# Maxima of attention group 1 moved into the last feed-forward units, and the products of the group loop regrouped

### Which function is being tuned?

```python
# x: (16, 512, 128); 16 heads of 8; 32 experts of width 64, top 8, one shared expert
xn = layernorm(x)
q, k, v = heads(xn @ Wq.T + bq), heads(xn @ Wk.T + bk), heads(xn @ Wv.T + bv)
scores = q @ k.T / sqrt(8) + alibi            # slopes[h] * (key - query)
weights = softmax(where(causal, scores, -inf))
attn = merge(weights @ v) @ Wo.T + bo
ffn = sum over the chosen experts of w[e] * (silu(xn @ Wg[e].T) * (xn @ Wu[e].T)) @ Wd[e].T
ffn = ffn + the same for the shared expert, unweighted
return x + attn + ffn
```

### What does the change do?

The maxima of group 1 are computed in units 29 to 33, through the score banks like those of group 0. Between the seven downward products now stand eight scores of group 0 and three maxima of group 2. The first turn of the old loop is written out; in it the ACT copy of the feed-forward output comes behind the move of the maxima. In the loop the three value products of the previous group stand in one block and one product of the current group at its end (before: two and two); score steps 8 and 9 stand next to each other, and maxima step 1 is parted around the turns. POOL sets group 3's keys apart ahead of its first diagonals.

```diff
-        K_APART_AT, MAXIMA_AT, MAX_TURN_AT = ((21, 22), (25, 26), (28, 29)), (24, 25, 26, 27, 28), 30
+        K_APART_AT, MAXIMA_AT, MAX_TURN_AT = ((21, 22), (25, 26), (28, 29)), ((24, 25, 26, 27, 28), (29, 30, 31, 32, 33)), 30
+        EARLY = len(MAXIMA_AT)
...
-        BANK = [... projections] + [("max", r, i) for r in range(NM) for i in range(2)]
+        BANK = [... projections] + [("max", n, r, i) for n in range(EARLY) for r in range(NM) for i in range(2)]
...
@@ gpsimd
+                if n == 0:
+                    pool.wait_ge(max_split, 2)
+                    k_set_apart(APART - 1)
                 clear_diagonal(n, first)
                 clear_diagonal(n, second)
-                k_set_apart(n + APART - 1)
+                if n:
+                    k_set_apart(n + APART - 1)
@@ scalar
-                exponentials(n, 5)
+                for p in range(5, TURN_AT):
+                    exponentials(n, p)
+                move_maxima(n + 1)
                 if n == 0:
                     finish_ffn(1)
-                for p in range(6, TURN_AT):
-                    exponentials(n, p)
-                move_maxima(n + 1)
@@ vector
-            for r in range(4):
-                maximum(1, r)
-            for n in range(NG - 1):
+            maximum(1, NM - 1)
+            split_maxima(1)
+            for r in range(3):
+                maximum(2, r)
+            add_ffn(1)
+            maximum(2, 3)
+            for n in range(1, NG - 1):
                 maximum(n + 1, 4)
                 split_maxima(n + 1)
...
@@ tensor
             for at, k in enumerate(range(first_down, SOON)):
-                # maxima(1, 0..3) before at 1, 2, 4, 6; scores(0, 0..5) in pairs before at 2, 4, 6
+                if at == 0:
+                    scores(0, 0)
+                    scores(0, 1)
+                if at == 1:
+                    pe.wait_ge(gate_free, ALL_UNITS)
+                    pe.wait_ge(hidden_full, ALL_UNITS)
+                    maxima(2, 0, [1])
+                    scores(0, 2)
+                    maxima(2, 0, [0])
+                if at == 3:
+                    scores(0, 3)
+                    scores(0, 4)
+                    maxima(2, 1)
+                if at == 5:
+                    scores(0, 5)
+                    scores(0, 6)
+                if at == 6:
+                    scores(0, 7)
+                    maxima(2, 2)
                 down(k)
+            turn_maxima(1)
+            scores(0, 8)
+            maxima(2, 3, [1])
+            scores(0, 9)
+            maxima(2, 3, [0])
+            transpose_ffn(1)
+            scores(1, 0)
+            multiply(0, key_order(0)[0])
...
                 scores(n, 4)
+                multiply(n - 1, key_order(n - 1)[1])
                 multiply(n - 1, key_order(n - 1)[2])
                 multiply(n - 1, key_order(n - 1)[3])
...
                 turn_maxima(n + 1)
                 if ahead:
+                    maxima(ahead, 1, [1])
+                scores(n, 8)
+                scores(n, 9)
+                if ahead:
                     maxima(ahead, 2, [1])
-                scores(n, 8)
                     maxima(ahead, 2, [0])
-                scores(n, 9)
                 multiply(n, key_order(n)[0])
-                multiply(n, key_order(n)[1])
```

More of the change, by code:

```diff
@@ L226, in program @@
         max_ps = [quad[:, 2 * n:2 * n + 2, :] for n in range(2)]
+        LAST_FIRST = 1
         score_pair = outer.enter_context(nc.psum_tensor("score_pair", [P, 2, S], F32))
@@ L271, in program @@
         SPLIT_ATTENTION_AT, QK_AT, VALUES_AT, ROWS_AT = 7, ((9, 10), (19, 20)), (12, 14), (11, 12, 13, 14)
-        K_APART_AT, MAXIMA_AT, MAX_TURN_AT = ((21, 22), (25, 26), (28, 29)), (24, 25, 26, 27, 28), 30
+        K_APART_AT, MAXIMA_AT, MAX_TURN_AT = ((21, 22), (25, 26), (28, 29)), ((24, 25, 26, 27, 28), (29, 30, 31, 32, 33)), 30
+        EARLY = len(MAXIMA_AT)
         FIRST_MAXIMA_AT = 32
-        MAXIMA_BEFORE, SCORES_BEFORE = (1, 2, 4, 6), (2, 4, 6)
         NORMALISE_AT = 5
@@ L286, in program @@
         projections = [(QK_AT[b][w], w, ("kq"[w], b)) for b in range(B) for w in range(2)] + [(k, 2, ("values", b)) for b, k in enumerate(VALUES_AT)]
-        BANK = [use for _, _, use in sorted(projections)] + [("max", r, i) for r in range(NM) for i in range(2)]
+        BANK = [use for _, _, use in sorted(projections)] + [("max", n, r, i) for n in range(EARLY) for r in range(NM) for i in range(2)]
         RING = len(BANK)
@@ L912, in maximum @@
             def maximum(n, r):
-                if n == 0:
-                    dve.wait_ge(score_full, BANK_READY["max", r, 1])
+                if n < EARLY:
+                    dve.wait_ge(score_full, BANK_READY["max", n, r, 1])
                     ps, done, by = score_pair[:, :, :], score_free, 2
                 else:
-                    R = (n - 1) * NM + r
+                    R = (n - EARLY) * NM + r
                     for p in range(2):
                         dve.wait_ge(max_full[p], R + 1)
-                    ps, done, by = max_ps[R % 2], max_free, 1
+                    ps, done, by = max_ps[(R + LAST_FIRST) % 2], max_free, 1
                 out = parts[n % 2]
@@ L930, in split_maxima @@
                 out = parts[n % 2]
-                if n:
-                    dve.wait_ge(max_free, n * NM)
+                if n >= EARLY:
+                    dve.wait_ge(max_free, (n - EARLY + 1) * NM)
                 else:
-                    dve.wait_ge(score_free, BANK_READY["max", NM - 1, 1])
+                    dve.wait_ge(score_free, BANK_READY["max", n, NM - 1, 1])
                     dve.wait_ge(zeroed, 2)
@@ L1006, in _ @@
                     break
-                if k - 1 in MAXIMA_AT:
-                    maximum(0, MAXIMA_AT.index(k - 1))
-                if k - 1 == MAXIMA_AT[-1]:
+                for n in range(EARLY):
+                    if k - 1 in MAXIMA_AT[n]:
+                        maximum(n, MAXIMA_AT[n].index(k - 1))
+                if k - 1 == MAXIMA_AT[0][-1]:
                     split_maxima(0)
@@ L1032, in _ @@
                     maximum(n + 2, 0)
[L1033 to L1036, removed]
+                divide(n - 1)
                 if n + 2 < NG:
@@ L1067, in take_bank @@
                 if (at - RING) % 3 == 2 and 0 <= at - BANK.index(("score", NG - 1, 0)) < 3:
-                    pe.wait_ge(max_free, (NG - 1) * NM)
+                    pe.wait_ge(max_free, (NG - EARLY) * NM)
                 elif at == RING + 2:
@@ L1173, in late_down @@
                 if k == SOON and h == 0:
-                    pe.wait_ge(max_free, (NG - 1) * NM - 1)
+                    pe.wait_ge(max_free, (NG - EARLY) * NM - 1)
                 pe.wait_ge(weighted, weighted_before(k))
@@ L1215, in maxima @@
                 spans = [(qb, kb, end + 1, 0)] if qb == other else [(qb, kb, kb + 1, 0), (other, end, end + 1, 1)]
-                outs = {pair: (max_ps[R % 2][:, pair, :] if n else take_bank("max", r, pair)).rearrange("p (m i k) -> p m i k", m=PAIRED, i=2) for pair in pairs}
+                outs = {pair: (max_ps[(R + LAST_FIRST) % 2][:, pair, :] if n >= EARLY else take_bank("max", n, r, pair)).rearrange("p (m i k) -> p m i k", m=PAIRED, i=2) for pair in pairs}
                 for qb, first, past, at in spans:
@@ L1222, in maxima @@
                         if qb != past - 1:
-                            last.then_inc(max_full[pair] if n else score_full, 1)
+                            last.then_inc(max_full[pair] if n >= EARLY else score_full, 1)
                     if qb == past - 1:
@@ L1281, in multiply_half @@
                     if h:
-                        pe.wait_ge(max_free, n * NM)
+                        pe.wait_ge(max_free, (NG - EARLY) * NM)
                     else:
@@ L1357, in _ @@
                     transpose_weights()
[L1358 to L1362, removed]
+                for n in range(EARLY):
+                    if k in MAXIMA_AT[n]:
+                        if k == MAXIMA_AT[n][0]:
+                            pe.wait_ge(fixed_in, FIXED_LANDED)
+                            wait_rows(pe, n)
+                        maxima(n, MAXIMA_AT[n].index(k))
                 if k == MAX_TURN_AT:
@@ L1367, in _ @@
             for at, k in enumerate(range(first_down, SOON)):
-                if at == MAXIMA_BEFORE[0]:
+                if at == 0:
+                    scores(0, 0)
+                    scores(0, 1)
+                if at == 1:
                     pe.wait_ge(gate_free, ALL_UNITS)
                     pe.wait_ge(hidden_full, ALL_UNITS)
[L1371 to L1377, removed]
-                down(k)
+                    maxima(2, 0, [1])
[11 more added lines that the diff above has]
+                    maxima(2, 2)
+                down(k)
+            turn_maxima(1)
[6 more added lines that the diff above has]
+            multiply(0, key_order(0)[0])
             halves = iter([(k, h) for k in range(SOON, ALL_UNITS) for h in range(2)])
```

(32 more changed lines are left out.)

### What does the profiler show before the change?

How to read it: one execution, slowest core, us unless ns; L and a number is a source line. 1 busy time by engine, 2 the same in 40 slices (tenths; PEclk the granted TensorE clock), 3 DMA queues, 4 the chain that set the end, 5 groups by cost and what they waited for, 6 DMA issues and landing times.

```text
span 174.1 us, 3181 instructions; the slowest of 8 cores (171.1 to 174.1 us)
## 1 busy us (share of the span) xinstructions
PE 166.8 (96%) x1090; PEld 111.4 (64%) x1090; DVE 107.1 (62%) x219; ACT 99.3 (57%) x195; POOL 94.1 (54%) x114
## 2 busy tenths in 40 slices
PE   5999999999999899999999799999999999999993
PEld 2388887886865356665544447676666767668672
DVE  0789888799555444931454877898989886131001
ACT  3368846533654212350724558999999998755410
POOL 4257742690243799999601643777776726363100
PEclk9999999999999999999999969999999999999999
DMA  4899994387047599997765550000000000001002
GB/s 99 195 265 231 274 131 52 59 172 155 19 127 193 161 218 249 240 225 200 214 194 100 103 92 4 0 0 4 2 0 4 0 4 0 0 4 60 0 4 64
DMA packets 12409, 17.92 MB, mean 103 GB/s; under 512 B 2600, under 2 KB 6184, under 8 KB 12200
## 3 DMA queue, kind: packets, MB, share of 16 engines
q1 hardware_dynamic: 11336, 15.58, 35.4%
q0 software_dynamic: 784, 2.00, 7.7%
q10 hardware_dynamic: 272, 0.13, 0.3%
HBM read 13.90 MB, written 0.66 MB: 84 GB/s over the span
## 4 chain that ended last, share of the span: by engine, by line
PE 77%; DVE 7%; DMA 7%; POOL 3%; ACT 2%; issue 2%; SPq 1%; DVEq 0%; POOLq 0%
PE sums_ps L1170 11%; PE sums_ps L1269 11%; PE score_pair L1251 7%; PE quad L1221 6%; PE quad L1179 5%; DMA raw<-wt_rows 5%; PE quad L1089 5%; PE quad L1091 5%; PE quad L1090 5%; PE quad L1200 4%; PE score_pair L1333 3%; PE misc_ps L1251 2%; PE sums_ps L1085 2%; DVE hidden L883 2%; DMA wt_rows<-wt 2%
## 5 line engine op out<-in xcount | busy, mean ns | idle before, releaser
L487 POOL TENSOR_TENSOR hidden<-hidden,raw 128x512 f32<-128x512 f32 x32 | 40.1, 1285 | 5.1 <-DMA raw<-wt_rows 5.0
L543 POOL TENSOR_SCALAR_AFFINE_SELECT hidden<-hidden 128x512 f32<-128x512 f32 x32 | 20.0, 637 | 37.0 <-ACT hidden L698 37.0
L586 ACT ACTIVATE hidden<-quad 128x512 f32<-128x512 f32 x34 | 19.9, 598 | 28.3 <-PE quad L1091 23.7
L698 ACT ACTIVATE hidden<-score_pair 128x512 f32<-128x512 f32 x54 | 30.6, 598 | 9.2 <-PE score_pair L1251 8.6
L927 DVE TENSOR_REDUCE parts<-quad 128x4 f32<-128x1024 f32 x28 | 33.6, 1217 | 3.5 <-PE quad L1221 2.4
L883 DVE TENSOR_TENSOR hidden<-quad,hidden 128x512 f32<-128x512 f32 x34 | 23.1, 688 | 17.1 <-PE quad L1091 8.9
L1089 PE MATMUL quad<-xt_hi,gate_up 128*128 128x512 f32 x66 | 28.5, 431 | 0.2 <-DVE hidden L883 0.2
L1221 PE MATMUL quad<-gate_up,kq_rows 64*128 64x512 f32 (+1 forms) x84 | 25.8, 413 | 1.5 <-DVE parts L927 1.5
L1170 PE MATMUL sums_ps<-hidden,wd 128*128 128x512 f32 x52 | 25.5, 604 | 0.7 <-POOL hidden L487 0.6
L1091 PE MATMUL quad<-xt_lo,gate_up 128*128 128x512 f32 x66 | 26.1, 395 | 0.0
L1090 PE MATMUL quad<-xt_hi,gate_up 128*128 128x512 f32 x66 | 26.0, 394 | 0.0
(11 more groups left out here) (164 smaller groups left out, 239.6 us busy)
## 6 DMA issues: line engine op xcount, KB each, us to landing
raw<-wt_rows SPq DMA_DIRECT2D x30, 256.0 KB, 4.6
kq_rows<-kq_split SPq DMA_DIRECT2D x36, 64.0 KB, 2.4
wd<-in_wd SPq DMA_DIRECT2D x1, 1088.0 KB, 8.7
raw<-in_wg SPq DMA_DIRECT2D x3, 256.0 KB, 6.4
raw<-in_wu SPq DMA_DIRECT2D x3, 256.0 KB, 8.4
kq_rows<-in_fixed POOLq DMA_DIRECT2D x4, 192.0 KB, 4.6
kq_rows<-kq_split POOLq DMA_DIRECT2D x12, 64.0 KB, 3.6
raw<-wt_rows SPq DMA_DIRECT2D x4, 128.0 KB, 3.6
```

The lines of the kernel that those rows point to most:

```text
L487: pool.tensor_tensor(slot, slot, spread[:, c % SPREAD_RING, r % CHUNK, :], ALU.mult).then_inc(weighted, 1)
L698: act.activation(weight_pieces(chunk, pair), score_pieces(chunk, bank("score", n, p)), ACT.Exp).then_inc(score_free, 1)
```

### What were the times without the change?

| what | before |
|---|---|
| time, median of 3 | 175.7 us (174.73 to 176.33) |
| the profiled execution's own time | 175.85 us |
| its span (slowest core, 4) | 174.1 us |
| spans of the 8 cores | 171.1 to 174.1 us |
| PE busy | 166.8 us (96%) |
| DVE busy | 107.1 us (62%) |
| ACT busy | 99.3 us (57%) |
| POOL busy | 94.1 us (54%) |

### Faster or slower?

Slower: a run takes 4.8% more time than it did.

The change made the kernel slower: 184.85 us (median of 6 runs, 183.71 to 185.28) against 175.72 us (174.73 to 176.72), a ratio of 1.0479 with a 95% interval from 1.0421 to 1.0536. The 184.85 us are the median of all six executions; in four of them, the profiled one (185.19 us) among them, one half of the chip ran slower than the other, and the ratio rests on the two others, 184.51 and 183.71 us.

The account below looks back on a forecast made before the run. PE was taken as nearly always occupied, with two holes bounding the gain. Waits -0.6 us (-1.54 us, about 0.9 us returning), clock -1.1 us, loop and tail -0.2 us: -1.9 us, so 173.8 us, from 171.8 to 176.2.

Parts of the forecast that it names:

- the waits of 0.85 and 0.69 us leave the path (-1.54 us): After the seven downward products, PE's two waits for the vector engine's maxima of group 1 were to vanish: -1.54 us.
- A new wait of about 0.9 us behind the move of the maxima: At the feed-forward output's turn, 2.18 us of ACT move and copy against about 1.3 us of PE work: about 0.9 us returns.
- Two thirds of the 1.7 us of low clock are won back (-1.1 us): Behind the old hole PE's clock averaged 0.66 over 5 us, costing 1.7 us; a shorter, broken-up hole was to save 1.1 us.
- Loop and tail -0.2 us: In loop and tail, a shorter block before and ACT's earlier start were to outweigh 0.43 us added before the copy: -0.2 us.
- the risk that the longer block of products starves ACT: In the loop, ACT would wait the full 0.43 us more in seven groups: +3.0 us; no chance of its own.
- The strongest way to the other side, 178.1 us: ACT starved in the loop (+3.0 us), clock falling again in the new hole, only 0.6 us won; slower by over 1%: 0.14.

### Why was the prediction wrong?

The prediction was 173.8 us, faster by 1.1%; measured were 184.85 us, slower by 4.8%. **The main cause is two stops of PE in the transition from the units to the loop (1.15 + 1.49 us, then 0.88 + 0.45 us on the slowest core), and the falls of PE's clock behind them.** With both stops mended the kernel took 1.0110 times the time of the kernel before instead of 1.0479 times.

- **The five maxima steps of group 1 in units 29 to 33 only do the same products earlier, and the waits of 0.85 and 0.69 us leave the path (-1.54 us): this step failed.** The old waits left, and waits of 1.15 and 1.49 us came. I looked at PE's load in the units and not at what VectorE has ahead of the reads in its program: in unit 33 it adds the first feed-forward output before it reads step 3, and that addition waits for transposes that PE makes in the same unit. Nor did I see that the first scores go into the two banks from which step 4 is still being read. With the addition moved behind the maxima and the scores one downward product later, that stretch took 2.27 us less on a core at full clock, and the kernel 1.0275 instead of 1.0479 times the time before. Even with both stops mended the transition took 23.57 us where it had taken 23.53, so the 1.54 us were not won. Besides, the products earlier are not quite the same: alone between full-array products, each step pays about 0.2 us for the change back, which it had mostly shared with scores.
- **A new wait of about 0.9 us behind the move of the maxima: right in kind, too small.** On a full-clock core PE waited 0.89 us for the copy of the feed-forward output and 0.45 us more for its addition, 1.34 us. With the copy first and a value product to fill the time, 0.50 us came back on such a core; in the time of the kernel the gain isn't clear of the noise (1.0429 and 1.0479, with overlapping intervals).
- **Two thirds of the 1.7 us of low clock are won back (-1.1 us): this failed too, with its sign.** It hung on the holes getting smaller. There were two, of 2.64 and 1.33 us of waits on the slowest core, where one of 0.9 us was forecast, and from the copy of the first feed-forward output to the sums of group 0 the slowest core lay 5.4 us above a full-clock core, before 1.4 us: 4.0 us lost. With the first hole gone, PE was busy 4.97 of 5 us there and kept full clock.
- **Loop and tail -0.2 us, with the risk that the longer block of products starves ACT: wrong in sign, and the risk mostly elsewhere.** Each turn of the loop went from 7.66 to 7.88 us. Putting the products back two and two left it at 7.88, and with the old order of scores and maxima but the block of three it was 7.76. The chain of waits runs over PE alone, so ACT's wait before its copy, which grew by 0.12 us, was not what held the loop. That maxima step 1, parted around the turns, is what costs is read from the chain and not shown by a run of its own. With the loop order alone on the old kernel the ratio was 1.0036 (0.9990 to 1.0083); by its trace that is 0.84 us, a tenth of the loss.
- **The strongest way to the other side, 178.1 us,** had the right hint in it, the clock falling again, but it was tied to a wait of ACT in the loop, and it left out any new wait of PE for VectorE.

About 1% (1.9 us) is left with both stops mended. The extra changes between two kinds of product (1.2 us, an estimate) and the longer turns of the loop (0.84 us by the trace) are of that size together, but no run took them out one by one, so this part of the account is argued and not shown.

### What carries over to other kernels?

When work moves into an earlier stage, write down for every engine that takes part what stands ahead of it in that engine's own program there, and for every bank who still reads it; a load that fits on average says nothing of an instruction that waits ahead of yours. On several cores a stop of PE can cost more than its length: taking 2.27 us of waits out made the slowest core 3.6 us faster by the ratios. Small products that use half of the array are best kept together: here each change back to full-array products cost about 0.2 us. When two halves of the array run side by side, look at the neighbours of each half before you part them.

### What did the hardware show that I had not expected?

- One program, one hole: in the changed kernel the granted clock was 0.50 on core 0 from 93 to 98 us, and 1.00 on core 2, with PE busy for 2.37 and 2.38 of the 5 us from 88 us on. Over the run the cores ranged from 0.963 to 1.000.
- A kernel with both holes mended ran on another chip. There core 5 was granted 0.81 from 20 to 30 us while its PE was busy the whole time, 0.81 in every microsecond of it, so neither of the two levels that the transition shows (0.50 and 1.00); core 0 had 0.86 at 15 to 20 us, 0.84 at 20 to 25 us and 0.91 from 40 to 60 us. From 60 us on all eight cores had 1.00, with PE as busy. The kernel before was 1.8 us slower on that chip (176.92 and 175.09 us).
- Two full-array downward products took 0.86 us, and 1.06 us right behind a maxima step, whose products use 64 rows (core 2 of the kernel before).
- An order of PE's instructions that changes nothing in their number or size changed the loop by 0.22 us in 7.66 us.
